# Cross-attention and stream mixing on one core: mixing coefficients of a group loaded at once and turned by TensorE, and the side tasks placed anew

**Profile.** How to read it: one execution, slowest core, us unless ns; L and a number is a source line. 1 busy time by engine, 2 the same in 40 slices (tenths; PEclk the granted TensorE clock), 3 DMA queues, 4 the chain that set the end, 5 groups by cost and what they waited for, 6 DMA issues and landing times.

```text
span 2717.5 us, 35313 instructions
## 1 busy us (share of the span) xinstructions
PE 2462.5 (91%) x12004; PEld 1956.8 (72%) x12004; DVE 1760.6 (65%) x4242; ACT 1162.3 (43%) x2439; POOL 1061.7 (39%) x979
## 2 busy tenths in 40 slices
PE   7999999999999898999999899898988989889774
PEld 6878778787777786777767677786766767767521
DVE  3545545465767677555766758765687775876687
ACT  4444444445443443445444354434435334443233
POOL 1525445352616243361615426152351442614410
PEclk9999999999999999999999899999999989999877
DMA  6113122222121221334233231233414233131176
GB/s 224 55 55 101 63 94 70 91 73 86 40 93 55 67 89 63 95 91 127 81 114 120 85 113 65 75 104 107 126 58 123 96 101 111 62 115 32 60 206 182
DMA packets 200145, 255.72 MB, mean 94 GB/s; under 512 B 43550, under 2 KB 109854, under 8 KB 199966
## 3 DMA queue, kind: packets, MB, share of 16 engines
q1 hardware_dynamic: 199966, 253.47, 29.6%
HBM read 177.53 MB, written 75.89 MB: 93 GB/s over the span
## 4 chain that ended last, share of the span: by engine, by line
PE 66%; DVE 20%; POOL 5%; issue 4%; ACT 3%; DMA 0%; SPq 0%; DVEq 0%; POOLq 0%; ACTq 0%
PE kc_bank L638 15%; PE big L697 12%; PE tb L739 4%; PE big L612 4%; PE big L613 4%; PE big L614 3%; PE tb L624 3%; PE big L671 3%; DVE stats L880 3%; PE tb L682 3%; PE tb L753 3%; PE big L673 3%; PE big L672 3%; PE misc L719 3%; PE kc_bank L716 2%
## 5 line engine op out<-in xcount | busy, mean ns | idle before, releaser
L1252 ACT COPY turned<-tb 128x512 f32<-128x512 f32 x512 | 298.4, 586 | 847.7 <-PE tb L682 557.7
L697 PE MATMUL big<-merged,turned 128*128 128x256 f32 x2048 | 506.7, 392 | 10.8 <-ACT turned L1252 9.2
L638 PE MATMUL kc_bank<-ctxt,turned 128*128 128x256 f32 x2048 | 484.7, 383 | 25.7 <-ACT turned L1252 25.7
L697 PEld LDWEIGHTS big<-merged,turned 128*128 128x128 f32 x2048 | 394.9, 196 | 77.8 <-issue 10.6
L638 PEld LDWEIGHTS kc_bank<-ctxt,turned 128*128 128x128 f32 x2048 | 378.5, 193 | 80.4 <-issue 36.7
L1481 POOL TENSOR_TENSOR in_l<-x_sb,in_h 128x512 fp32r<-128x512 f32 x128 | 167.4, 1334 | 650.4 <-ACT in_h L1292 650.4
L1506 POOL TENSOR_TENSOR q_sb<-q_sb,qsum 128x1024 f32<-128x1024 f32 x128 | 243.6, 1903 | 271.5 <-DVE qsum L962 271.5
L753 PE MATMUL tb<-mix_ld,mix_w 121*96 121x512 f32 (+2 forms) x324 | 192.9, 696 | 100.7 <-POOL mix_w L1488 67.6
L853 DVE TENSOR_REDUCE kmax<-big 128x1 f32<-128x512 f32 x256 | 175.2, 684 | 155.3 <-PE big L614 154.1
L612 PE MATMUL big<-in_h,wk_h 128*128 128x512 f32 x512 | 248.6, 485 | 17.7 <-ACT k_exp L1243 14.2
L671 PE MATMUL big<-wq_h,in_h 128*128 128x512 f32 x512 | 236.8, 463 | 17.3 <-DVE q_sb L950 17.0
(11 more groups left out here) (148 smaller groups left out, 4475.2 us busy)
## 6 DMA issues: line engine op xcount, KB each, us to landing
mix_ld<-streams SPq DMA_DIRECT2D x157, 240.0 KB
ctxt<-in_ctx_t SPq DMA_DIRECT2D x64, 512.0 KB, 4.2
x_sb<-in_x SPq DMA_DIRECT2D x64, 512.0 KB, 6.2
x_tr<-in_x_t SPq DMA_DIRECT2D x64, 512.0 KB, 6.6
streams<-x_sb SPq DMA_DIRECT2D x64, 512.0 KB, 2.9
stage<-in_ctx SPq DMA_DIRECT2D x60, 512.0 KB, 4.1
out<-mix_out SPq DMA_DIRECT2D x157, 192.0 KB, 2.2
streams<-y_sb SPq DMA_DIRECT2D x32, 256.0 KB, 2.0
```

Source lines behind the costliest of these rows:

```text
L638: t = nc.tensor.matmul(kc_bank[:, 0:C], turned[n % 3][:, j * P:(j + 1) * P], ctxt[:, nt, :], start=nt == 0, stop=nt == NT - 1)
L697: t = nc.tensor.matmul(big[2 + p % 2][:, half], turned[n % 3][:, dt * P:(dt + 1) * P], merged[:, dt, :], start=dt == 0, stop=dt == DT - 1)
L1252: nc.scalar.copy(turned[k % 3][:], tb[n % 2][:]).then_inc(s_tba, 1)
```

**Timings so far.**

- median of 3 runs: 2718.76 us
- profiled execution: 2719.25 us, span 2717.5 us
- PE busy: 2462.5 us (91%)
- DVE busy: 1760.6 us (65%)
- ACT busy: 1162.3 us (43%)
- POOL busy: 1061.7 us (39%)
- chain that ended last: PE 66%, DVE 20%, POOL 5%, issue 4%
- mix matmuls (line 753): 192.9 us busy, 696 ns each, 324 of them; 100.7 us idle before them, 67.6 us of it until POOL's `mix_w`

**Reference program.**

```python
# x, ctx: (16, 256, 2048) float32; DIM 256, 8 heads of 64
x = x + attn(layernorm(x), ctx)      # k: softmax over n; q: softmax over a head's 64; context = k v^T
                                     # out / norm(out over channels) * g * sqrt(256)
def ffn(x):                          # x = layernorm(x): (16, 256 tokens, 4 streams * 512)
    x_norm = x * rsqrt(mean(x * x) + eps)
    H_res  = x_norm @ W_res.T + base     # 4 x 4 per token, then 50 Sinkhorn rounds, a gate and the identity
    H_pre  = softmax(x_norm @ W_pre.T + base);  H_post = softmax(x_norm @ W_post.T + base)
    y = einsum('btnc,btn->btc', x_streams, H_pre) @ W_branch
    return einsum('btij,btjc->btic', H_res, x_streams) + einsum('btc,btn->btnc', y, H_post)
x = x + ffn(layernorm(x))
```

**Patch.** Coefficients: a group's coefficients and biases are stored together in one DRAM array, and come back as one row per tile (up to 43 partitions of 24 x 24 numbers) into the context staging buffers. ScalarE sorts them by stream, TensorE turns them with five transposes, ScalarE copies the result to `tile_co` (partition = row of a tile, one column per tile). The two small loads per tile go away, the matrix depends on `tile_co` alone and has three buffers in place of five, and the bias is added by ScalarE's copy out of PSUM. Five memsets at the start go away.

Order: a mix tile is put behind every third place, with places of round 0 of A and B left out of the count and of use; Sinkhorn steps take other places; statistics and mean come four and two places later; in the query stage the next batch's first key logits and the drain's returned pairs (places 16 and up) are issued behind the attention output and query transpose of the same place; the last group's stream rows are loaded ahead of its coefficients.

```diff
-            put(keys[8 + i], "stat", b, i)
-        put(keys[14], "mean", b)
+            put(keys[12 + i], "stat", b, i)
+        put(keys[16], "mean", b)
...
-        put(keys[15], "shift", b)
+        put(keys[17], "shift", b)
...
-    PACE = 4
+    PACE = 3
...
-                if place[0] == "B" and place[2] or place[0] == "Q" and place[2] >= 5]
+                if place[0] == "Q" and 5 <= place[2] < NT + 4 or place[0] == "B" and (place[2] >= 2 or place[2:] > (1, 1))
+                or place[0] == "A" and place[2] >= 2 and place[3]]
...
+        end += 1
+        while end < len(order_of_places) and (order_of_places[end][0] == "Q" or order_of_places[end][2] not in (1, 2)):
+            end += 1
+        put(order_of_places[end] if end < len(order_of_places) else TAIL, "coefs", gr)
+        put(order_of_places[end + 4] ..., "sort coefs", gr)
+        put(order_of_places[end + 5] ..., "turn coefs", gr)
...
+        if place[0] != "Q" and place[2] == 0:
+            continue
         since += 1
...
+    known += len(MIX_TILES[LAST])
     put_loads(TAIL)
...
     put(TAIL, "coefs", LAST)
+    put(TAIL, "sort coefs", LAST)
+    put(TAIL, "turn coefs", LAST)
     for n in range(CT * STREAMS // 2):
         put(TAIL, "own first", n)
...
# store_coefs: store, wait, load back
+                w.wait_ge(s_coef, (gr + 1) * 16)
+                w.wait_ge(s_cl, b * NQ * CT)
+                nc.sync.dma_start(come_back[0:full], coef_rows[first - full * TOK:first].rearrange("(k c) s i -> k (c s i)", c=TOK)
+                                  ).then_inc(s_coefld, 16)
...
# load_mix
-                nc.sync.dma_start(mix_co[k][0:count * PARTS, :], coef_rows[tokens].rearrange("c s i -> (c s) i")).then_inc(
-                    s_mixld[k], 16)
-                nc.sync.dma_start(mix_w[k][ONES:ONES + 1, 0:count, :], bias_rows[tokens].rearrange("(a c) i -> a c i", a=1)
...
# TensorE, "turn coefs"
+                        for i in range(STREAMS):
+                            nc.tensor.transpose(bank[0:ROWS, i * TILES:i * TILES + tiles],
+                                                by_stream[0:tiles, i * ROWS:(i + 1) * ROWS], ident[0:tiles, 0:tiles])
+                        t = nc.tensor.transpose(bank[0:TOK * STREAMS, STREAMS * TILES:STREAMS * TILES + tiles],
+                                                biases[0:tiles], ident[0:tiles, 0:tiles])
...
# TensorE, query stage
-                    if b + 1 < NB and i in (17, 19, 21, 23):
-                        key_logits(b + 1, 0, (17, 19, 21, 23).index(i))
-                    if i >= NT and i % 2 == 0 and i < NT + 10:
-                        return_pair(b, (i - 10) // 2)
                     if 5 <= i < NT + 5:
                         attention_out(b, i - 5)
                     if 10 <= i < NT and i % 2 == 0:
                         return_pair(b, (i - 10) // 2)
                     if 4 <= i < NT + 4:
                         query_transpose(b, i - 4)
+                    if b + 1 < NB and i in (17, 19, 21, 23):
+                        key_logits(b + 1, 0, (17, 19, 21, 23).index(i))
+                    if i >= NT and i % 2 == 0 and i < NT + 10:
+                        return_pair(b, (i - 10) // 2)
...
# ScalarE, mix_bank
-                nc.scalar.copy(mix_out[n % 2][0:rows, :], tb[m % 2][0:rows, :]).then_inc(s_tba, 1)
+                nc.scalar.activation(mix_out[n % 2][0:rows, :], tb[m % 2][0:rows, :], ACT.Identity,
+                                     bias=tile_co[gr % 2][0:rows, STREAMS, at:at + 1]).then_inc(s_tba, 1)
...
# GpSimd, mix_matrix
-                w.wait_ge(s_mixld[k], (n // LOADS + 1) * 48)
+                w.wait_ge(s_tba, SCALAR_READS["coefs", gr])
+                if n >= 3:
+                    w.wait_ge(s_tb, TB["mix", n - 3] + 1)
```

More of the change, by code:

```diff
@@ L34, in wait_ge, with xattn_ffn @@
             self.engine.wait_ge(sem, value)
-def xattn_ffn(nc, x, ctx, ctx_t, x_t, wq_t, wk_t, wv_t, wo_t, bo, g, w_maps_t, base, gate, w_branch, streams, coef_rows, bias_rows, out):
+def xattn_ffn(nc, x, ctx, ctx_t, x_t, wq_t, wk_t, wv_t, wo_t, bo, g, w_maps_t, base, gate, w_branch, streams, coef_rows, out):
     NB, C, N = x.shape
@@ L60, in xattn_ffn @@
     PARTS = STREAMS + 1
-    ONES = TOK * PARTS
+    ROWS = TOK * PARTS
+    COEFS = (PARTS + 1) * STREAMS
     MIX_TILES = [[(FIRST[n] * C + at, min(TOK, size * C - at)) for at in range(0, size * C, TOK)]
@@ L86, in xattn_ffn @@
         for i in range(NQ):
-            put(keys[8 + i], "stat", b, i)
-        put(keys[14], "mean", b)
+            put(keys[12 + i], "stat", b, i)
+        put(keys[16], "mean", b)
         for i in range(NQ):
             for ct in range(CT):
-                put(keys[16 + CT * i + ct], "center", b, ct, i)
+                put(keys[18 + CT * i + ct], "center", b, ct, i)
         late = keys[25:] + [("Q", b, i) for i in range(STEPS)]
@@ L134, in xattn_ffn @@
         end = order_of_places.index(free[-1])
-        put(order_of_places[end + 1], "coefs", gr)
+        end += 1
+        while end < len(order_of_places) and (order_of_places[end][0] == "Q" or order_of_places[end][2] not in (1, 2)):
+            end += 1
+        put(order_of_places[end] if end < len(order_of_places) else TAIL, "coefs", gr)
+        put(order_of_places[end + 4] if end < len(order_of_places) else TAIL, "sort coefs", gr)
+        put(order_of_places[end + 5] if end < len(order_of_places) else TAIL, "turn coefs", gr)
         ready.append((end + 1, len(MIX_TILES[gr])))
@@ L148, in put_mix @@
         nonlocal made, mixed
-        while made < min(mixed + 2, loaded):
+        while made < min(mixed + 2, loaded, sum(map(len, MIX_TILES[:LAST]))):
             put(place, "matrix", made)
@@ L166, in xattn_ffn @@
     known += sum(count for _, count in ready)
+    left = known - mixed
+    known += len(MIX_TILES[LAST])
     put_loads(TAIL)
-    left = known - mixed
     for n in range(SINK):
@@ L200, in use_tb @@
         tb_at.setdefault(place, []).append(name)
-        mine = SCALAR_READS if name[0] in ("fg", "pre", "y", "mix") else VECTOR_READS
+        mine = SCALAR_READS if name[0] in ("fg", "pre", "y", "mix", "coefs") else VECTOR_READS
         mine[name] = len(mine) + 1
@@ L211, in use_tb_behind @@
                 use_tb(place, "mix", task[1])
+            elif task[0] == "turn coefs":
+                use_tb(place, "coefs", task[1])
     for place in order_of_places:
@@ L247, in xattn_ffn @@
     with stack:
+        TILES = max(map(len, MIX_TILES))
         def sb(name, shape, dt=F32):
@@ L259, in xattn_ffn @@
         s_mixld = [sem(f"s_mixld{i}") for i in range(LOADS)]
-        s_coef = [sem(f"s_coef{i}") for i in range(2)]
+        s_coef = sem("s_coef")
+        s_coefld = sem("s_coefld")
+        s_sorted = sem("s_sorted")
         s_yst = [sem(f"s_yst{i}") for i in range(CT)]
@@ L350, in xattn_ffn @@
         mix_ld = [sb(f"mix_ld{i}", [P, COLS]) for i in range(LOADS)]
-        mix_co = [sb(f"mix_co{i}", [P, STREAMS]) for i in range(LOADS)]
-        mix_w = [sb(f"mix_w{i}", [P, TOK, STREAMS]) for i in range(LOADS)]
+        mix_w = [sb(f"mix_w{i}", [P, TOK, STREAMS]) for i in range(3)]
+        tile_co = [sb(f"tile_co{i}", [P, PARTS, TILES]) for i in range(2)]
         mix_mask = sb("mix_mask", [P, TOK])
@@ L377, in xattn_ffn @@
         skz_all, skp_all, skw_all = (sb(n, [P, TMAX, STREAMS, STREAMS]) for n in ("skz", "skp", "skw"))
-        sku_all, skv_all, ska_all, skb_all, skr_all, bias_all = (
-            sb(n, [P, TMAX, STREAMS]) for n in ("sku", "skv", "ska", "skb", "skr", "bias"))
-        coef_all = sb("coef", [P, TMAX, PARTS, STREAMS])
+        sku_all, skv_all, ska_all, skb_all, skr_all = (
+            sb(n, [P, TMAX, STREAMS]) for n in ("sku", "skv", "ska", "skb", "skr"))
+        coef_all = sb("coef", [P, TMAX, PARTS + 1, STREAMS])
+        bias_all = coef_all[:, :, PARTS, :]
         soft_all = sb("soft", [P, TMAX, 2])
@@ L404, in xattn_ffn @@
         last_group = len(mix_tiles) - len(MIX_TILES[LAST])
+        come_back = stage[0][:].rearrange("p t n -> p (t n)")[:, 0:TOK * COEFS]
+        by_stream = stage[1][:].rearrange("p t n -> p (t n)")[:, 0:STREAMS * ROWS]
+        biases = stage[1][:].rearrange("p t n -> p (t n)")[:, STREAMS * ROWS:STREAMS * (ROWS + TOK)]
         def kl_count(b, dt, i):
@@ L428, in xattn_ffn @@
         SK_ACTS = 5 + 3 * -(-(SINKHORN_ITERS - 1) // REFRESH) + 1
-        CONSTS = 11
+        CONSTS = 10
         SK_STEPS = 3 + 1 + 4 + 1 + 3 + sum(
@@ L446, in sync_program @@
             ]
+            turning = -1
             def load_ctx(b, i):
@@ L453, in load_ctx @@
                     w.wait_ge(s_wkl, 1)
+                if turning >= 0:
+                    w.wait_ge(s_tb, TB["coefs", turning] + 1)
                 nc.sync.dma_start(staged(b, i),
@@ L486, in behind @@
             def behind(place):
+                nonlocal turning
+                b = place[1] if place != TAIL else NB - 1
                 for task in tasks.get(place, ()):
@@ L496, in behind @@
```

(98 more changed lines are left out.)

2 lines of the change are left out of this document (removed).

**After the run.** New time over old: 0.9625, so faster.

The changed kernel takes 2616.94 us, the median of 4 runs (2615.0 to 2620.57), against 2719.01 us for the kernel before beside it. The ratio is 0.9625, 95% interval 0.9608 to 0.9642: 102 us faster.

A forecast was written before the change was run, and what follows sets the result against it. TensorE was taken to bound the kernel up to 2573 us, then VectorE's last Sinkhorn steps; 40 + 15 + 5 - 4 - 3 - 5 - 4 = 44 us gave 2675 us, range 2645 to 2706 us.

The forecast's parts named there:

- the mix tiles: Batch boundary: mixes in round 0 wait for a matrix standing on GpSimd behind the norm's power; moving them removes 40 us.
- the tail: After the stream: 3 us lost before ScalarE's first exponential, 5 us at the end where own rows wait behind coefficient transfers.
- the drain: Query stage: reordering gives the last returned pairs other work to hide behind, saving half of 30.6 us, 15 us.
- the turning: TensorE's stream: turning four groups' coefficients and three more mixes there cost some 4 us.
- waits that change their name: Waits that are not removed but only return under another name: 4 us taken off the gain.
- the clock: TensorE's granted clock: a little of it may return, counted as 5 us gained.
- the small loads: Coefficient loads dropped by the change: said to matter less than moving the mixes, with no size of their own.
- the idle share before mixing: TensorE idles 58 of 1050 us before mixing; at that share, about 43 us are extra over the mixing stretch.

**Why the prediction was right on the mix tiles and the tail, and wrong on the size.**

The main cause of the 102 us is the new order, not the new coefficient path: with the order changed and the coefficients still loaded tile by tile the kernel took 2604.3 us, 12.6 us less than with both. Four moves make up the order. Added one after the other to the kernel before, the drain order (the next batch's key logits and the last returned pairs behind the attention output) gave 48.7 us (2670.2), the statistics' places cost 5.7 us (2675.9), the Sinkhorn steps' places gave 46.5 us (2629.4) and the mix places 25.1 us (2604.3). They aren't independent: the mix places alone, on the kernel before, gave 38.2 us.

The forecast was 44 us: 47 us in the stream without the clock (40 for the mix tiles and 15 for the drain, less 4 for the turning and 4 for waits that change their name), 5 us for the clock, and 8 us given back in the tail. By the profiled executions the change gave 75.7 us of idle time and 38.8 us of busy time in the stream, and gave back 11.7 us in the tail. The steps that failed are the drain at 15 us, the clock at 5 us, and no term for the statistics and the Sinkhorn steps.

- **The mix tile behind the norm's power: right, the size in part by luck.** The forecast read the 47.2 us of matrix waits as a tile in a place of round 0 whose matrix stands on GpSimd behind the power, and gave 40 us for taking the tiles out; the small loads were to matter less. With the mix places alone changed the waits fell to 1.7 us and the kernel took 2682.0 us, 38.2 us less. But of 45.5 us of waits removed 27 us came back as longer waits for the turned tile of the key context and for the key exponentials, other waits shrank, and 10 us came from the clock. In the full change half of this wait is removed by another move first: the Sinkhorn steps leave the end of the query stage, and the waits fall from 44.7 to 23.8 us ahead of any change to the tiles.
- **Where idle time was looked for: too narrow.** The forecast took the idle share before mixing as the floor and counted about 43 us above it. Yet batches 1 to 7 became 47 us shorter, some 41 us of it by waits and clock that the mix tiles had no part in.
- **The drain: right in mechanism, sized at a third.** "Half of 30.6 us, 15 us" was its term. Two errors: 30.6 us was the wait in the mixing stretch alone, while all batches together held 46.0 us; and the wait fell to 6.3 us, not to half. Against that the attention output's wait for its turned tile grew by 13.9 us. With the drain order alone the kernel took 2670.2 us, 48.7 us less. In its trace 25.2 us of the 49.7 us in the stream are idle time and 24.5 us are the same matmuls at a higher clock.
- **The clock: counted at 5 us, and it gave 38.8 us.** TensorE's busy time in the stream fell from 2378.1 to 2339.3 us, with 19 matmul records more in it, and the granted clock there rose from 0.97 to 0.99. The trace shows that it hangs on waits: the matmuls that started 0.23 us apart ahead of the 6.75 us gap at a batch boundary started 0.43 us apart behind it, at a granted clock of 0.51 over 4.9 us. But it isn't a fixed share of the wait removed. The drain order gave 25.2 us of idle and 24.5 us of busy time; the statistics' and steps' places together 37.8 us (170.3 to 132.5) and 2.1 us (2353.6 to 2351.5); the mix places behind them 18.8 us (132.5 to 113.7) and 7.0 us (2351.5 to 2344.5). These are single executions, which differ by some us for one kernel. Why the drain order gave so much more of the clock isn't shown.
- **The statistics and the Sinkhorn steps: no term at all.** The forecast gave these moves nothing, and together they are worth 40.8 us (2670.2 - 2629.4). The key context's wait for its turned tile (25.7 us in 8 waits) had a reason that the trace before shows: VectorE reads four key maxima, with two statistics between each, so the exponentials on ScalarE, and the turn behind them, come late:

```profile
317.48 1.28 DVE L880 BATCH_NORM_STATS2 stats<-x_sb 128x6 f32<-128x512 f32 x2
318.67 0.68 DVE L853 TENSOR_REDUCE kmax<-big 128x1 f32<-128x512 f32 x1
319.26 1.28 DVE L880 BATCH_NORM_STATS2 stats<-x_sb 128x6 f32<-128x512 f32 x2
...
320.45 0.68 DVE L853 TENSOR_REDUCE kmax<-big 128x1 f32<-128x512 f32 x1
...
323.14 0.69 ACT L1243 ACTIVATE k_exp<-big,kmax 128x512 f32<-128x512 f32 x1 [5.09 <-DVE kmax L860]
...
324.54 0.67 PE L638 MATMUL kc_bank<-ctxt,turned 128*128 128x256 f32 x2 [2.78 <-ACT turned L1252]
```

  These lines are of the kernel before, in batch 2. In the changed kernel the four maxima run in one go of 2.46 us. With the statistics moved alone onto the drain order the kernel took 2675.9 us, no gain, since the steps crowded their new place; with steps and statistics moved it took 2629.4 us, with the steps alone 2645.8 us. What the steps' places gave shows in GpSimd's wait before the norm's power at the batch boundary, which fell from 112.2 to 85.0 us.
- **The tail: right.** 3 us at its start and 5 us at its end were forecast for the coefficients' way through DRAM. Against the kernel with the new order but the old coefficients, the tail of the changed one is 8.9 us longer (155.6 against 146.7 us); against the kernel before it is 11.7 us longer, the other 2.8 us came with the order. By the two timelines: from the last copy into `x_sb` to the last group's first exponential 9.3 against 7.2 us, the Sinkhorn steps 102.5 against 101.6 us, from the last coefficient to the first own row 7.8 against 0.2 us, and from there to the end 36.0 against 37.7 us. The 7.8 us are the chain of the changed kernel:

```profile
2571.79 3.10 DMA coef_rows<-coef
...
2575.23 1.32 DMA stage<-coef_rows
...
2577.80 0.54 PE tb L788 x4
2578.45 0.34 ACT tile_co L1381
2578.79 0.72 ACT k_exp L1387
```

  The own rows need none of the turned coefficients; they only stand behind them in ScalarE's order, and VectorE waits 8.55 us for them. The 8 us that the forecast gave this round trip is close. The Trainium skill, "DMA: Bandwidth & Descriptors", section "Anatomy of one DMA" (for the path issued from GpSimd), puts the fixed cost at about 2.0 us, most of it the receipt from the target memory. In this trace, whose transfers SyncE issues, the store to DRAM took 3.10 us, and the last of the two loads back took 1.32 us, less than that fixed cost; here the measurement decides.
- **The turning in the stream: 4 us were counted, and it costs 1 to 4 us.** The streams with old and new coefficients end at 2458.2 and 2459.1 us in the profiled executions. The two medians differ by 12.6 us and the two profiled executions by 9.8 us. The profiled one with the old coefficients was the slowest of its four (2606.9 us, 2.6 us above the median), so between 0.9 us (by the profiles) and 3.7 us (12.6 less the tail's 8.9) are lost in the stream. Most of the coefficient path's cost is in the tail.
- **The range.** 2645 to 2706 us was centred on 44 us of gain. With the drain at 49 us in place of 15, 41 us for steps and statistics together, the mix places at the 25 us that these left, and no clock term beside them, since the measured sizes hold it, 2675 us becomes 2620 us.

**What to carry to other kernels.**

When one engine bounds the kernel and its clock falls behind gaps, list every wait of that engine over the whole run, also where the change seems not to act, and price each moved task by what stands behind it in its engine's order. Work with slack (statistics, iterations, preparation) belongs where no short chain back to the bounding engine is open, and two such tasks should not be sent to the same place: here the second move decided whether the first one paid. Don't put a round trip through DRAM ahead of work in an in-order engine that doesn't need its result.

**What the runs showed of the hardware that was not expected.**

The share of the clock in a wait's price, and how it varies: with the order of the drain alone, 39.7 us of one wait removed gave 25.2 us less idle time and 24.5 us less busy time, over the same 11868 matmul records; moving statistics and Sinkhorn steps on top gave 37.8 us less idle time and only 2.1 us less busy time. The gaps of that wait went from up to 5.9 us to at most 1.0 us, and the granted clock of batches 4 to 7 rose from 0.98 to 0.99, that of batches 12 to 15 from 0.94 to 0.96. And ScalarE's copy with a bias took 684 ns where the plain copy of the same 96 x 512 tile took 581 ns; at 162 tiles that is 17 us of ScalarE, which is not what bounds this kernel.
